# A decoder layer on eight cores: silu's bias, token maxima, rounding and norm 2 placed on other engines, and new orders

**Profiler page.** One profiled execution on the slowest core, in us unless ns is written; L12 is line 12 of the kernel. 1 busy time (PEld: TensorE's weight loads), 2 busy tenths in 40 slices (PEclk: granted clock), 3 DMA queues, 4 the chain that ended last, 5 costly groups with the idle time before them and its releaser, 6 DMA issues.

```text
span 103.6 us, 3120 instructions; the slowest of 8 cores (100.0 to 103.6 us)
## 1 busy us (share of the span) xinstructions
PE 91.9 (89%) x1295; PEld 75.5 (73%) x1295; DVE 59.7 (58%) x152; ACT 49.5 (48%) x93; POOL 31.8 (31%) x65
## 2 busy tenths in 40 slices
PE   5956299999999999999999999999999999995470
PEld 5925179887778678697779888879888797793230
DVE  1414771299602274041597388863587669789951
ACT  2531056577896864788973721046934240321000
POOL 6860608599566015700362020330030000000000
PEclk9999957999999999999999999999999999999955
DMA  2899999400000000000000000000000000001111
GB/s 67 244 135 337 290 284 315 167 0 0 0 9 0 0 0 9 0 0 9 0 0 6 0 0 6 0 0 6 0 6 0 0 6 0 6 0 51 51 49 56
DMA packets 4798, 5.47 MB, mean 53 GB/s; under 512 B 688, under 2 KB 4272, under 8 KB 4784
## 3 DMA queue, kind: packets, MB, share of 16 engines
q1 hardware_dynamic: 4240, 4.75, 15.8%
q10 hardware_dynamic: 544, 0.52, 1.9%
HBM read 4.75 MB, written 0.52 MB: 51 GB/s over the span
## 4 chain that ended last, share of the span: by engine, by line
PE 72%; DVE 14%; DMA 7%; issue 3%; SPq 1%; POOL 1%
PE psum L925 20%; PE psum L1090 11%; PE psum L974 10%; PE psum L993 8%; DMA x_in<-x 7%; PE psum L1038 7%; PE psum L930 3%; PE psum L1114 3%; PE psum L1082 3%; PE psum L1099 2%; DVE act_out L752 2%; PE psum L1002 2%; DVE hq L643 2%; DVE mx L731 2%; DVE act_out L635 2%
## 5 line engine op out<-in xcount | busy, mean ns | idle before, releaser
L398 ACT ACTIVATE A<-psum 128x1024 f32<-128x1024 f32 x20 | 19.4, 1022 | 8.5 <-PE psum L974 8.5
L254 POOL TENSOR_SCALAR ve<-mv 128x1 f32<-128x1 f32 x12 | 4.2, 351 | 34.4 <-DVE mv L594 34.4
L270 POOL TENSOR_SCALAR_AFFINE_SELECT A<-A 128x1024 f32<-128x1024 f32 x8 | 10.5, 1339 | 6.8 <-ACT A L398 6.8
L1090 PE MATMUL psum<-hs,diags 64*64 64x128 f32 (+2 forms) x384 | 12.3, 273 | 0.0
L974 PE MATMUL psum<-qT,kT 32*128 32x256 f32 x160 | 12.0, 416 | 0.2 <-DVE qT L614 0.2
L1090 PEld LDWEIGHTS psum<-hs,diags 64*64 64x64 f32 x384 | 10.4, 132 | 0.8
L993 PE MATMUL psum<-A,V 128*32 128x128 f32 x320 | 10.2, 275 | 0.0
L925 PE MATMUL psum<-xn1T,wqk 128*128 128x128 f32 x64 | 9.4, 303 | 0.9 <-ACT xn1T L380 0.9
L925 PEld LDWEIGHTS psum<-xn1T,wqk 128*128 128x128 f32 x64 | 8.6, 214 | 2.1 <-ACT xn1T L380 1.3
L993 PEld LDWEIGHTS psum<-A,V 128*32 128x32 f32 x320 | 8.3, 110 | 2.1 <-issue 2.0
L974 PEld LDWEIGHTS psum<-qT,kT 32*128 32x128 f32 x160 | 7.4, 188 | 2.3 <-issue 1.5
(11 more groups left out here) (107 smaller groups left out, 156.4 us busy)
## 6 DMA issues: line engine op xcount, KB each, us to landing
act_out<-w_up SPq DMA_DIRECT2D x1, 1024.0 KB, 9.8
act_out<-w_down SPq DMA_DIRECT2D x1, 1024.0 KB, 10.3
wqk_raw<-w_qk ACTq DMA_DIRECT2D x2, 256.0 KB, 4.3
ctxT<-ctx_cols SPq DMA_DIRECT2D x1, 512.0 KB, 11.7
ctxR<-ctx_rows SPq DMA_DIRECT2D x1, 512.0 KB, 13.6
out<-xn SPq DMA_DIRECT2D x4, 128.0 KB, 1.7
x_in<-x SPq DMA_DIRECT2D x2, 128.0 KB, 3.0
x_in<-x SPq DMA_DIRECT2D x1, 256.0 KB, 7.4
```

The lines of the kernel that those rows point to most:

```text
L254: pool.tensor_scalar(ve[n][:, t:t + 1], mv[n][:, t, 1:2], LN_EPS, None, ALU.add).then_inc(var_ready[n], 1)
L270: pool.affine_select(out=own, in_=own, compare_op=ALU.is_ge, fill=0.0, base=0, pattern=[[0, 2 * KD * PAIR], [1, P]], channel_multiplier=-1 ...
L398: act.activation(A[:, c % RING, 2 * h:2 * h + 2, :, :, :].rearrange("p r m e n -> p (r m e n)"), psum[:, 2 * h:2 * h + 2, :].rearrange("p ...
L1090: ins = pe.matmul(bank_view(bank, w, c, b)[col:col + Q, n, :], diags[row:row + Q, f, tap, :], hs[row:row + Q, f, a + tap:e + tap], start=F ...
```

**Timings so far.**

| what | value |
| --- | --- |
| median of 3 runs | 104.87 us (103.79 to 105.12) |
| profiled execution: its own time | 105.33 us |
| its span on the slowest core, core 7 | 103.6 us (cores 100.0 to 103.6) |
| busy TensorE, VectorE, ScalarE, GpSimd | 91.9, 59.7, 49.5, 31.8 us |
| chain that ended last, by engine | TensorE 72%, VectorE 14%, DMA 7%, issue 3%, GpSimd 1% |
| granted TensorE clock, 40 slices | 0.9 or more, but 0.5 and 0.7 in slices six and seven (13.0 to 18.1 us) |
| silu, line 465 | 16 instructions, mean 382 ns |

**Task.**

```python
def act_quant(x):
    scale = 127.0 / clip(max(abs(x), axis=-1), 1e-05)
    return clip(round(x * scale), -128, 127) / scale
def weight_quant(w):
    scale = 1.0 / clip(mean(abs(w)), 1e-05)
    return clip(round(w * scale), -1, 1) / scale
x = x + attention(layernorm(x), Wq, Wk, Wv) @ Wo
h = layernorm(x); x = x + (gelu(h @ ctx.T) * (h @ ctx.T)) @ ctx
h = act_quant(layernorm(x)) @ weight_quant(w1).T          # 256 -> 1024
h = silu(conv3(h, along the tokens, per channel) + conv_b)
x = x + act_quant(h) @ weight_quant(w2).T                 # 1024 -> 256
```

**Modification.** The bias split, the picking matrix and the bias products go, and silu takes the bias as its per-partition operand, one call for each channel block. For token tiles 0 and 1 VectorE reduces the silu output over the channel blocks in place (`block_max`), one transpose turns that, and a short reduction ends it; tiles 2 and 3 (`ROW_MAX_TILES`) keep the row transposes. Norm 2, the centring ahead of norm 3, the second half of the row rounding, the rounding of the hidden values and both undo factors move from VectorE to GpSimd. The weights of q and k load by input half instead of by q and k, and the last two tiles of x load on ScalarE's queue behind them. TensorE gets nine more idle products ahead of the first projections. All five lists of calls are in a new order; waits that an earlier call already covers are made once.

```diff
+    ROW_MAX_TILES = (2, 3)
+    POOL_ROUNDED = (0, 1, 2, 3)
...
         @block.sync
             load_x(0, 0, 1)
             load_x(1, 1, 1)
-            load_x(2, 2, T - 2)
...
         @block.gpsimd
+            def norm(n, t):
+                pool.wait_ge(rstd_ready[n], t + 1)
+                pool.tensor_scalar((xn1, xn2)[n][:, t, :], (x_in, x1)[n][:, t, :], mv[n][:, t, 0:1], rs[n][:, t:t + 1],
+                                   ALU.subtract, ALU.mult).then_inc((xn1_ready, xn2_ready)[n], 1)
+            def centre3(t):
+                pool.tensor_scalar(xn3[:, t, :], x2[:, t, :], mv[2][:, t, 0:1], None,
+                                   ALU.subtract).then_inc(centred3, 1)
+            def quantised_rows(t):
+                pool.tensor_scalar(xq[:, t, :], xn3[:, t, :], -MAGIC, None, ALU.add).then_inc(xq_ready, 1)
+            def round_hidden(t, h):
+                pool.wait_ge(hidden_scaled, 2 * t + h + 1)
+                pool.tensor_scalar(hq[:, 4 * h:4 * h + 4, a:e], act_out[:, 4 * h:4 * h + 4, a:e], MAGIC, -MAGIC,
+                                  ALU.add, ALU.add).then_inc(hq_ready[1], 1)
...
-            def split_bias():
-            def build_picker():
...
         @block.scalar
-                fs = bank_blocks(w, c, b)
-                act.activation(act_out[:, fs[0]:fs[-1] + 1:2, a:e], bank_view(bank, w, c, b),
-                               ACT.Silu).then_inc(silu_ready, 1)
+                for n, f in enumerate(bank_blocks(w, c, b)):
+                    ins = act.activation(act_out[:, f, a:e], bank_view(bank, w, c, b)[:, n, :],
+                                         ACT.Silu, bias=cb[:, f:f + 1])
+                ins.then_inc(silu_ready, 1)
...
-            for s, loaded in enumerate((wq_loaded, wk_loaded)):
-                act.dma_start(wqk_raw[:, :, s * D:(s + 1) * D],
-                              w_qk.rearrange("(k p) n -> p k n", p=P)[:, :, s * D:(s + 1) * D]).then_inc(loaded, 16)
+            for k in range(KD):
+                act.dma_start(wqk_raw[:, k, :], w_qk[k * P:(k + 1) * P, :]).then_inc(wqk_loaded[k], 16)
+            act.dma_start(x_in[:, 2:T, :], x[2 * P:L, :].rearrange("(t p) d -> p t d", p=P)).then_inc(x_loaded[2], 16)
...
         @block.vector
+            def block_max(w):
+                a, e = BLOCK_MAX[w]
+                dve.wait_ge(silu_ready, silus_of_half(w, 1))
+                dve.wait_ge(silu_ready, silus_of_half(w, 0))
+                dve.tensor_reduce(am[:, a:e], act_out[:, :, a:e].rearrange("p f t -> p t f"),
+                                  AX.X, ALU.max, apply_absolute_value=True).then_inc(block_max_ready, 1)
+            def token_max(t, bank):
+                dve.wait_ge(hidden_in_psum, maxima(t))
+                dve.tensor_reduce(mx4[:, t, 0:1], psum[:, bank, 0:P], AX.X, ALU.max).then_inc(token_max_ready, 1)
...
-            split_heads(0, 4)
             norm(0, 2)
             norm(0, 3)
+            split_heads(0, 5)
             sum_weights(0)
...
+            hidden_max(2, 0, 5)
+            scale_hidden(1, 0)
+            scale_hidden(1, 1)
+            hidden_max(2, 1, 6)
+            hidden_max(3, 0, 7)
+            token_clip(2)
+            hidden_max(3, 1, 4)
+            token_inverse(2)
+            token_clip(3)
+            token_inverse(3)
+            finish(0, 1)
+            scale_hidden(2, 0)
+            scale_hidden(2, 1)
+            scale_hidden(3, 0)
+            scale_hidden(3, 1)
+            finish(1, 5)
+            finish(2, 7)
+            finish(3, 4)
...
         @block.tensor
-                for b, bank in enumerate(banks):
-                    for n, f in enumerate(bank_blocks(w, c, b)):
-                        pe.matmul(bank_view(bank, w, c, b)[:, n, :], cb_rows[:, :], picker[:, f, 0:e - a],
-                                  start=(n == 0), stop=False, skip_group_check=True)
...
+            def max_rows(t, bank, *after):
+                pe.wait_ge(block_max_ready, block_maxima(t))
+                free(*after)
+                pe.transpose(psum[:, bank, 0:P], am[:, t * P:(t + 1) * P], ident[:, :]).then_inc(hidden_in_psum, 1)
...
             keep_warm(9, 0, ones)
+            keep_warm(6, 3, ones)
             norm1_transpose(0, 4)
-            project(0, 0, 4, (xn1T_ready, 1))
-            project(1, 0, 5)
-            norm1_transpose(1, 4, (q_ready, 1))
-            norm1_transpose(2, 6)
+            keep_warm(3, 3, ones)
+            project(1, 0, 4, (xn1T_ready, 1))
+            project(0, 0, 5)
+            values_of(0, 4, (k_ready, 1))
+            norm1_transpose(1, 6)
+            norm1_transpose(2, 7)
+            norm1_transpose(3, 5, (q_ready, 1))
             scores(0, 0)
```

More of the change, by code:

```diff
@@ L195, in last_up, with maxima, rounded, block_maxima @@
             return up_part(t, UP_PARTS[t] - 1)
+        def maxima(t):
+            return sum(2 if i in ROW_MAX_TILES else 1 for i in range(t + 1))
+        def rounded(t, h):
+            return sum(2 for i in range(t) if (i in POOL_ROUNDED) == (t in POOL_ROUNDED)) + h + 1
+        BLOCK_MAX = {}
+        for w in range(T):
+            a, e = WINDOW[w]
+            first = a if (w > 0 and w - 1 not in ROW_MAX_TILES) else w * P
+            last = e if w not in ROW_MAX_TILES else w * P
+            if last > first:
+                BLOCK_MAX[w] = (first, last)
+        def block_maxima(t):
+            return len([w for w in BLOCK_MAX if w <= min(t + 1, T - 1)])
         def bank_blocks(w, c, b):
@@ L324, in _ @@
             pool.memset(hs[:, :, L + 1:L + 2], 0.0).then_inc(consts_ready, 1)
-            build_picker()
+            build_ident64()
+            cast_identity()
             var_eps(0, 0)
@@ L351, in _ @@
             mask(2, 1)
-            split_bias()
             var_eps(1, 0)
             rstd(1, 0)
+            norm(1, 0)
             var_eps(1, 1)
             rstd(1, 1)
+            norm(1, 1)
             mask(3, 0)
             mask(3, 1)
+            var_eps(2, 0)
+            centre3(0)
+            rstd(2, 0)
+            row_undo(0)
+            quantised_rows(0)
             var_eps(1, 2)
             rstd(1, 2)
-            var_eps(2, 0)
-            rstd(2, 0)
+            norm(1, 2)
+            centre3(1)
             var_eps(2, 1)
             rstd(2, 1)
+            row_undo(1)
             var_eps(1, 3)
             rstd(1, 3)
+            quantised_rows(1)
+            norm(1, 3)
             var_eps(2, 2)
+            centre3(2)
             rstd(2, 2)
+            row_undo(2)
+            quantised_rows(2)
             var_eps(2, 3)
+            centre3(3)
             rstd(2, 3)
+            row_undo(3)
+            quantised_rows(3)
+            token_undo(0)
+            token_undo(1)
+            round_hidden(0, 0)
+            round_hidden(0, 1)
+            round_hidden(1, 0)
+            round_hidden(1, 1)
+            token_undo(2)
+            token_undo(3)
+            round_hidden(2, 0)
+            round_hidden(2, 1)
+            round_hidden(3, 0)
+            round_hidden(3, 1)
         @block.scalar
@@ L476, in _ @@
             act.wait_ge(consts_ready, 2)
             act.activation(gl[:, 0, 0, 0:1], ones[:, 0:1], ACT.Gelu)
-            heads_outside_dims(0, 1)
             heads_outside_dims(1, 0)
             xn1T_copy(0, 4)
-            k_copy(0, 5)
-            xn1T_copy(1, 4)
-            xn1T_copy(2, 6)
+            heads_outside_dims(0, 1)
+            k_copy(0, 4)
+            v_copy(0, 4)
+            xn1T_copy(1, 6)
+            xn1T_copy(2, 7)
+            xn1T_copy(3, 5)
             square(0, 0, 0)
@@ L485, in _ @@
             square(0, 0, 1)
-            k_copy(1, 6)
-            xn1T_copy(3, 5)
-            k_copy(2, 7)
+            k_copy(1, 5)
+            v_copy(1, 6)
             square(1, 1, 0)
             square(1, 1, 1)
-            k_copy(3, 5)
-            v_copy(0, 7)
-            v_copy(1, 6)
+            k_copy(2, 5)
+            sum_weights(1)
             square(1, 0, 0)
             square(1, 0, 1)
-            sum_weights(1)
+            oT_copy(0, 5)
+            k_copy(3, 7)
+            v_copy(2, 6)
@@ L497, in _ @@
             square(2, 2, 0)
             square(2, 2, 1)
-            oT_copy(0, 7)
-            oT_copy(1, 5)
+            oT_copy(1, 7)
             square(2, 0, 0)
+            onT_copy(0, 7)
             square(2, 0, 1)
[L503 to L506, removed]
+            v_copy(3, 5)
+            onT_copy(1, 6)
             square(2, 1, 0)
             square(2, 1, 1)
+            xn2T_copy(0, 6)
+            scale_weights(1)
@@ L523, in _ @@
+            onT_copy(2, 7)
+            gelu(1, 0, 5)
+            gelu(1, 1, 6)
             square(3, 2, 0)
             square(3, 2, 1)
[L525 to L532, removed]
+            oT_copy(3, 4)
+            xn2T_copy(2, 6)
+            xqT_copy(0, 6)
+            gelu(2, 0, 5)
+            onT_copy(3, 6)
             gelu(2, 1, 7)
-            xn2T_copy(3, 7)
@@ L535, in _ @@
             round_rows(1)
```

(225 more changed lines are left out.)

290 lines of the change are left out of this document (75 added, 215 removed).

**Predicted.** The prediction took TensorE to bound the kernel from 12.3 to 92.1 us and a VectorE chain to bound the end: 104.9 - 4.1 - 0.9 - 1.1 + 0.5 = 99.3 us, range 96.3 to 102.5 us.

**Outcome.** Slower: a run takes 8.1% more time than it did.

The kernel became slower: 112.94 us median (112.66 to 113.71, 4 runs) against 104.68 us (103.79 to 105.12, 4 runs), a ratio of 1.081 (95% interval 1.072 to 1.091). The forecast was 99.3 us, in a range of 96.3 to 102.5 us.

The account below looks back on a forecast made before the run.

Parts of the forecast that it names:

- products that leave TensorE: TensorE's chain: 2.6 us for eight groups of four bias products, 1.5 us for 16 row transposes becoming two, together 4.1 us.
- the clock early on: Early projections, after TensorE's idle stretch: low clock costs about 1.8 us; idle products and an earlier value product gain half, 0.9 us.
- the tail: VectorE's chain behind 92.1 us: 0.8 us and 0.7 us gained, 0.4 us given back, net 1.1 us.
- the roundings: Tail: four roundings at 0.35 us leave VectorE for GpSimd, estimated at 0.65 us per 512 elements; gain 0.7 us.
- norm and centring on GpSimd: Tiles whose norm and centring pass through the slower GpSimd bring new waits: 0.5 us given back.
- the prediction's own rival: GpSimd roundings 1.3 us each, last four 2.3 us dearer; norm, centring, row rounding stall TensorE; about 104 us; within 2%: 0.08.
- Only the last rounding was to show: Tail: roundings run on GpSimd behind each scaling, so only the last shows, estimated at 0.65 us.
- on TensorE almost without a break from 12.3 to 92.1 us: The chain of waits there stays on TensorE, so a removed product is worth its own time until another engine shows.
- finishes and undo factors out of the way: Tail: VectorE's last finish but two (0.48 us) and the undo factors leave the way to the last scales, 0.8 us.
- new reductions over the channels: VectorE: the replacing reductions cost about what its four dropped reductions did and should not surface.
- silu in more calls: Behind the last convolution: silu in 32 calls instead of 16 gives back 0.4 us.

**Why the prediction was wrong.**

The forecast was 99.3 us: 104.9 us less 4.1 us for products that leave TensorE, 0.9 us for the clock early on and 1.1 us in the tail (0.7 of them from the roundings), and 0.5 us given back for norm and centring on GpSimd. The kernel took 112.94 us. The main cause of the slowdown is GpSimd's rounding of the hidden values, at 1.97 us each in the mean where 0.65 us was assumed. But with all roundings back on VectorE the median core still took 102.35 us against 102.05 us before, so the 4.9 us that the other terms promised did not come either. What the runs showed of each:

- **Main cause, missed: the rounding of the hidden values.** The prediction took 0.65 us for one rounding of 512 elements on GpSimd and a gain of 0.7 us, with only the last one showing. It took 1.97 us in the mean, against 0.42 us on VectorE, and GpSimd does eight in one queue. With all roundings put back on VectorE, and nothing else, the stretch from the last convolution product to the end fell from 22.55 to 14.65 us and the median core's span from 108.4 to 102.35 us. The old kernel with only its roundings moved went from 105.1 to 109.5 us, its median core from 102.05 to 106.65 us. The failing step was reading a rate off a cast of 1,032 elements over 24 partitions (1.03 us) for arithmetic with two operations over 128 partitions. The kernel before also had a copy of 256 elements over 128 partitions at 0.64 us, and the prediction's own rival took 1.3 us for a rounding from it. Even that was too low by a third.
- **Also missed: what stands behind a rounding.** Only the last rounding was to show. The last four took 1.9 us each, slower than VectorE's scalings at 0.6 us that feed them, so they queued: 4.4 us. The first four cost 2.95 us more: with those of tiles 2 and 3 on VectorE the stretch took 17.6 instead of 14.65 us. By the traces this is because TensorE's new order has the products down of tiles 0 and 1 ahead of row transposes of tiles 2 and 3 and of the last scale spread. In the old order, with the same slow roundings, the first four cost nothing that the trace shows.
- **Right in direction, size open: what leaves TensorE.** 4.1 us were forecast for the bias products and 14 fewer transposes, and 0.5 us given back for norm and centring on GpSimd. From the last statistics of x to the last convolution product the kernel took 75.4 us instead of 79.8 us. That is 4.4 us less, for all the changes in this stretch together, and about 1 us of it is value products that now run before the stretch begins, while the start became 1.1 us longer. That the 4.4 us lie close to the terms of the forecast is in part luck; no run isolates the bias products. The prediction also read the chain of waits of the kernel before as on TensorE almost without a break from 12.3 to 92.1 us. It was on VectorE's quantising of the weights and the next tile's q and k for most of 20.2 to 27.1 us, while TensorE was busy with other work for 6.8 of those 6.9 us.
- **Not held: the low clock early on.** 0.9 us were forecast as gain from idle products. On the slowest core the last two tiles of x landed 9.5 us after issue instead of 7.4 us, TensorE was idle for 1.5 us between 13 and 21 us, and the granted clock was 0.79 there, as on the slowest core before. With the load put back on the first queue (and the roundings on VectorE) the median core took 99.75 instead of 102.35 us, and all eight cores of a profiled execution kept 0.99 to 1.00 between 12.3 and 18 us, where four of eight had fallen to 0.58 to 0.72. That median core is 2.3 us faster than before, less than half of the 4.9 us; the kernel's own times, 111.6 to 112.6 us, show no gain. The prediction looked at the idle products and not at the load that starts the work they are to bridge. The Trainium skill, page "TensorE: Matmul & The Clock Gate", Part 1, says that the throttled state is the default and activity releases it. The traces agree in the main: with the roundings on VectorE TensorE had been idle for 1.85 to 2.2 us between 10 and 14 us on the four cores that lost the clock, and for 1.1 to 1.7 us on the four that kept it. In the changed kernel one core kept it after 2.0 us of idle time, while another lost it after 1.8 us.
- **Not held: the rest of the tail.** Of the 1.1 us, 0.8 us were for finishes and undo factors out of the way, less 0.4 us for silu in more calls. With the roundings on VectorE this stretch took 14.65 us against 13.2 us before, 1.45 us more instead of 0.4 us less. By the traces of one core each, the scaling of tile 0 begins at 89.5 us instead of 83.1 us: its maximum waits for the 2.0 us reduction over the second window, which starts at 84.4 us, and the spread of its scale stands behind a group of convolution products. So the scaling of tile 1 falls behind the convolution. No run isolates this. The new reductions over the channels took 1.9 and 2.0 us, 4.1 us for all three against the 2.7 us of the four that they replace, which the prediction had called about equal; two short ones of 0.29 us each follow them.
- **The prediction's rival named the right mechanism.** It had the last four roundings 2.3 us dearer and TensorE stalled by norm and centring, about 104 us in all. From its own prices, four roundings at 1.3 us behind one scaling of 0.6 us against four scalings and four roundings at 0.35 us, the first figure is 2.0 us; 4.4 us were measured. With norm, centring and row rounding also on VectorE nothing was gained (103.8 against 102.35 us for the median core), so the second half is not borne out.

The parts sum up: 1.1 us at the start, 4.4 us gained in the middle, 7.9 us lost to GpSimd's rounding and 1.45 us to the new order of the end, 6.05 us in all by the medians over the cores. Over the whole span the roundings are worth 6.05 us (108.4 against 102.35 us), less than 7.9 us, in part because in the profiled execution without them start and middle came out 1.3 us longer; four cores had the low clock early on there, against three. The kernel's time rose by 8.3 us, more than that: it is set by the slowest core, and the cores spread with the landing of x. That last step is argued, not isolated.

**What to carry to other kernels.**

Price an operation on another engine by a row of the same operation over the same shape; here a copy and a cast of other shapes gave 0.65 to 1.3 us for what took 1.92 us. Work that was cheap enough to stand anywhere on one engine becomes a queue on a slower one: look for what stands behind its consumer in every in-order list. In the old order the four early roundings cost nothing that the trace shows and the late ones 4.6 us, so early pieces are the ones to move. A load's place in the queues belongs to the forecast when the first stage waits for it.

**What the runs showed of the hardware.**

GpSimd's tensor-scalar arithmetic over 128 partitions cost 3.4 to 4.8 ns for each element of a partition (0.87 to 1.24 us for 256, 1.92 us at the median for 512), against 0.42 us for the same 512 on VectorE, a ratio of 4.6. VectorE's work beside a rounding can lengthen it but does not make the 1.92 us. On the slowest core seven of eight roundings took 1.92 us, the last of them with VectorE idle. The one that began in the middle of four of VectorE's scalings (tensor times tensor, 512 elements a partition) took 2.3 us, and one scaling took 1.10 us instead of 0.68 us. GpSimd's undo factor of one element took 0.26 us alone and 1.34 us where it started together with two scalings that took 1.27 us, on all eight cores of the changed kernel.

The Trainium skill, page "GPSIMD Engine Reference", section 3.1, gives 768 ns for 512 elements as the best case of a tight loop, and 1.96 times VectorE's time for an add of two tensors. The rounding measured here, a tensor-scalar of two additions, differs from both and decides for its kind: 1.92 us at the median, 4.6 times VectorE's 0.42 us.
